# Expert results gated in their blocks, put back by plain stores and gathered by token in one batch of a four-layer kernel on one Trainium2 core

## The edit

A sorted row has two more columns, the token's two gates. In a block DVE picks the row's gate by the kind of its expert (`dest`) and multiplies it in as it copies the result from PSUM (`take_y`). Results of batch 0 are stored block by block in sorted order by plain transfers on SyncE's queue (`store_y`); in batch 1's blocks 3 to 10, and eight more at the end, GpSimd gathers them by token with 32 indirect reads (`get_y`). Batch 1's results are put back as before. `finish` is two plain additions of 128x512, `ln4` has two sets of statistics, the side tiles stand at blocks 7, 10 and 12 of batch 1, and the fourth tile of batch 0 comes last of all. Tiles at the end have buffers of their own, so that their loads wait for less.

```diff
-ROW = P + 2
+ROW = P + 4
...
+        stats = {k: [v] for k, v in stats.items()}
+        stats["ln4"].append((sb("bnln5", [P, CH, 6]), sb("mvln5", [P, CH, 2]), sb("rstdln5", [P, CH])))
+        shift = {k: [v] for k, v in shift.items()}
+        shift["ln4"].append(sb("shiftln5", [P, CH]))
-        gate = [sb(f"gate{b}", [P, 2, TC]) for b in range(NB)]
...
+        ORDER = (0, 1, 2, 4, 5, 6, 7, 3)
+        TURN = {u: r for r, u in enumerate(ORDER)}
+        SUM_AT = {NBK + 7: 0, NBK + 10: 1, NBK + 12: 2}
         did, didf = [sb(f"did{b}", [P, CH], U32) for b in range(RD)], sb("didf", [P, CH])
+        gsel, gdif = [sb(f"gsel{b}", [P, CH]) for b in range(RD)], sb("gdif", [P, CH])
         yl = [v.rearrange("p k (c q) -> p k c q", c=CH) for v in
-              (xs[0][:, :, :], xs[1][:, :, :], h0[:, 0:2, :], h0[:, 2:4, :])]
+              (xs[0][:, :, :], xs[1][:, :, :], h0[:, 0:2, :], xT_sb[:, 0:2, :], h0[:, 2:4, :], xs[0][:, :, :],
+               xs[1][:, :, :], h0[:, 0:2, :])]
...
-        s_ln = {k: (Steps(sem(f"s_{k}"), (2 * CH if k == "ln4" else 1) + CH + (CH - 1)),
+        s_ln = {k: (Steps(sem(f"s_{k}"), (2 if k == "ln4" else 1) + CH + (CH - 1)),
...
+        def kept(n):
+
+            if n < NBK:
+                return s_yst[n % RY], 16 * (n // RY + 1)
+            return s_ysc[n % RY], 16 * CH * len(range(n, NBK - 1, -RY))
...
-                    sp_.wait_ge(s_did, n - 1)
+                    sp_.wait_ge(s_gsel, n - 1)
+                if n >= NBK + 2:
+                    sp_.wait_ge(s_did, n - 1 - NBK)
                 sp_.dma_start(xg[n % 2][:], xs_d[b].rearrange("(n p c) r -> n p c r", p=P, c=CH)[j, :, :, :]).then_inc(s_xg[n % 2], 16)
...
+            def store_y(n):
+
+                sp_.wait_ge(s_ysb, n + 1)
+                sp_.dma_start(ys_d[0].rearrange("(n p c) q -> n p c q", p=P, c=CH)[n, :, :, :], ysb[n % RY]).then_inc(s_yst[n % RY], 16)
+
             def back(u):
 
                 b, i = divmod(u, NT // NB)
-                sp_.wait_ge(s_yg, 2 * NT)
-                for k in range(RY):
-                    sp_.wait_ge(s_ysc[k], 16 * CH * (((b + 1) * NBK + RY - 1 - k) // RY))
-                if u >= 4:
-                    sp_.wait_ge(s_ln["ln4"][0].sem, s_ln["ln4"][0].per * (u - 4) + 2 * CH)
-                sp_.dma_start(yl[u % 4], ys_d[b][0:2 * T, :].rearrange("(s p c) q -> p s c q", s=2, p=P)
-                              [:, :, CH * i:CH * (i + 1), :]).then_inc(s_yl[u % 4], 16)
+                for n in range(NB * NBK - RY, NB * NBK):
+                    sp_.wait_ge(*kept(n))
+                if u >= 5:
+                    sp_.wait_ge(s_ln["ln4"][0].sem, s_ln["ln4"][0].per * TURN[u - 5] + 2)
+                sp_.dma_start(yl[u], ys_d[b][0:2 * T, :].rearrange("(s p c) q -> p s c q", s=2, p=P)
+                              [:, :, CH * i:CH * (i + 1), :]).then_inc(s_yl[u - 4], 16)
 
             def store(u):
-                sp_.wait_ge(s_norm["ln4"], u + 1)
-                sp_.dma_start(out[:, CH * u:CH * (u + 1), :], o_sb[u % 4]).then_inc(s_out[u % 4], 16)
+                r = TURN[u]
+                sp_.wait_ge(s_norm["ln4"], r + 1)
+                sp_.dma_start(out[:, CH * u:CH * (u + 1), :], o_sb[r % 4]).then_inc(s_out[r % 4], 16)
 
             for b in range(NB):
                 last = NBK * (b + 1)
@@ -495,17 +518,17 @@
                     e = load_up(n)
                     if n + 2 < last:
                         load_x(n + 2)
+                    if 3 <= n < NBK + 3:
+                        store_y(n - 3)
                     load_down(n, e)
-                    for u in range(NT // NB):
-                        if n == NBK + 6 + 2 * u:
-                            back(u)
-                        if n == NBK + 9 + 2 * u:
-                            store(u)
+                    if n - 4 in SUM_AT and n < last - 1:
+                        store(SUM_AT[n - 4])
+            store(1)
+            store(2)
             for u in range(NT // NB, NT):
                 back(u)
-            for u in range(NT // NB - 1, NT - 1):
+            for u in ORDER[3:]:
                 store(u)
-            store(NT - 1)
             for k in range(4):
                 sp_.wait_ge(s_out[k], 16 * NT // 4)
...
-            bn, mv, _ = stats[k]
-            if t >= 1:
-                dve.wait_ge(s_ln[k][2], 4 * t)
+            sets = len(stats[k])
+            bn, mv, _ = stats[k][t % sets]
+            if t >= sets:
+                dve.wait_ge(s_ln[k][2], 4 * (t + 1 - sets))
...
-            bn, mv, rstd = stats[k]
+            sets = len(stats[k])
+            (_, mv, rstd), sh = stats[k][t % sets], shift[k][t % sets]
             L, r, per = nc.gpsimd, s_ln[k][2], 4
             pool.wait_ge(s_ln[k][1], t + 1)
-            if t >= 1:
-                pool.wait_ge(s_norm[k], t)
+            if t >= sets:
+                pool.wait_ge(s_norm[k], t + 1 - sets)
             L.tensor_scalar(rstd[:], mv[:, :, 1], EPS, None, ALU.add).then_inc(r, 1)
-            L.tensor_scalar(shift[k][:], mv[:, :, 0], -1.0, None, ALU.mult).then_inc(r, 1)
+            L.tensor_scalar(sh[:], mv[:, :, 0], -1.0, None, ALU.mult).then_inc(r, 1)
             pool.wait_ge(r, per * t + 1)
             L.tensor_tensor(rstd[:], rstd[:], half[:], ALU.pow).then_inc(r, 1)
             pool.wait_ge(r, per * t + 3)
-            L.tensor_tensor(shift[k][:], shift[k][:], rstd[:], ALU.mult).then_inc(r, 1)
...
-            st.then(dve, V.reciprocal, gate[b][:, 0, :], den[:])
-            yield
-            st.then(dve, V.tensor_tensor, gate[b][:, 1, :], e2[:], gate[b][:, 0, :], ALU.mult)
+            st.then(dve, V.reciprocal, x3[b][:, :, P + 2], den[:])
+            yield
+            st.then(dve, V.tensor_tensor, x3[b][:, :, P + 3], e2[:], x3[b][:, :, P + 2], ALU.mult)
...
                         keep(TC // 2 + q - QA - 2, ps[7])
                     if q == QS + 1:
                         sorter_act(act, 1)
-                    u, at = divmod(n - NBK - 8, 2)
-                    if 0 <= u < NT // NB - 1 and at == 0 and f == 2:
-                        ln_act(act, "ln4", u, o_sb[u % 4])
+                    if n - 2 in SUM_AT and f == 2:
+                        r = TURN[SUM_AT[n - 2]]
+                        ln_act(act, "ln4", r, o_sb[r % 4])
...
-            for u in range(NT // NB - 1, NT):
-                ln_act(act, "ln4", u, o_sb[u % 4])
+            for u in ORDER[3:]:
+                ln_act(act, "ln4", TURN[u], o_sb[TURN[u] % 4])
...
-                    dve.wait_ge(s_did, n)
+                    dve.wait_ge(s_gsel, n)
                 if n >= RD:
-                    dve.wait_ge(s_ysc[(n - RD) % RY], 16 * CH * ((n - RD) // RY + 1))
-                V.tensor_scalar(didf[:], xg[n % 2][:, :, P], kb[b][:, j:j + 1], float(T), ALU.not_equal, ALU.mult
-                                ).then_inc(s_did0, 1)
-                dve.wait_ge(s_did0, n + 1)
-                V.tensor_tensor(did[n % RD][:], didf[:], xg[n % 2][:, :, P + 1], ALU.add).then_inc(s_did, 1)
+                    dve.wait_ge(s_ysb, n + 1 - RD)
+                mine, kind = xg[n % 2][:, :, P], kb[b][:, j:j + 1]
+                V.scalar_tensor_tensor(out=gdif[:], in0=mine, scalar=kind, in1=xg[n % 2][:, :, P + 3],
+                                       op0=ALU.not_equal, op1=ALU.mult).then_inc(s_gdif, 1)
+                V.scalar_tensor_tensor(out=gsel[n % RD][:], in0=mine, scalar=kind, in1=xg[n % 2][:, :, P + 2],
+                                       op0=ALU.is_equal, op1=ALU.mult).then_inc(s_gdif, 1)
+                if b == 1:
+                    if n >= NBK + 1:
+                        dve.wait_ge(s_did, n - NBK)
+                    V.tensor_scalar(didf[:], mine, kind, float(T), ALU.not_equal, ALU.mult).then_inc(s_did0, 1)
+                dve.wait_ge(s_gdif, 2 * (n + 1))
+                V.tensor_tensor(gsel[n % RD][:], gsel[n % RD][:], gdif[:], ALU.add).then_inc(s_gsel, 1)
+                if b == 1:
+                    if n >= NBK + RD:
+                        dve.wait_ge(*kept(n - RD))
+                    dve.wait_ge(s_did0, n + 1 - NBK)
+                    V.tensor_tensor(did[n % RD][:], didf[:], xg[n % 2][:, :, P + 1], ALU.add).then_inc(s_did, 1)
                 yield
...
                 dve.wait_ge(s_yt, n + 1)
                 if n >= RY:
-                    dve.wait_ge(s_ysc[n % RY], 16 * CH * (n // RY))
+                    dve.wait_ge(*kept(n - RY))
                 if n == 0:
                     dve.wait_ge(s_scan, NT)
-                V.tensor_copy(ysb[n % RY], ps4[5]).then_inc(s_ysb, 1)
+                dve.wait_ge(s_gsel, n + 1)
+                V.tensor_tensor(ysb[n % RY], ps4[5], gsel[n % RD][:, :].unsqueeze(2).to_broadcast([P, CH, P]), ALU.mult
+                                ).then_inc(s_ysb, 1)
...
             def finish(u):
                 b, i = divmod(u, NT // NB)
-                st, y, o = s_ln["ln4"][0], yl[u % 4], o_sb[u % 4]
-                st.begin(u)
```

(67 more changed lines are left out.)

## What the kernel has to compute

```python
x = _layernorm(x + _L0_attn_ref(...))   # Mamba2 scan
x = _layernorm(x + _L0_ffn_ref(...))    # 8 experts of 64
x = _layernorm(x + _L1_attn_ref(...))   # (q x^T) x
x = _layernorm(x + _L1_ffn_ref(...))    # below: E=8, F=512, C=128, K=2
...
router_logits = x_flat @ router_w.T
router_probs = softmax(router_logits)
expert_weights, expert_indices = top_k(router_probs, K)
expert_weights = expert_weights / (sum(expert_weights, -1) + 1e-09)
for e in range(E):
    w_e = sum(where(expert_indices == e, expert_weights, 0.0), -1)
    h = relu(x_flat @ w1[e].T + b1[e])
    y = h @ w2[e].T + b2[e]
    out = out + w_e[:, None] * y
```

## Baseline

| what | before |
|---|---|
| median of 3 runs | 698.48 us (697.55 to 698.96) |
| the profiled execution | 695.06 us, span 693.3 us |
| PE busy | 524.9 us (76%) |
| DVE busy | 432.9 us (62%) |
| POOL busy | 375.8 us (54%) |
| ACT busy | 369.5 us (53%) |
| chain that ended last: PE, POOL, issue, DVE, ACT | 38%, 23%, 14%, 12%, 7% |
| `put_y` (L1788), in the chain | 12% of the span |

### One profiled run, no edit

How to read it: one execution, slowest core, us unless ns; L and a number is a source line. 1 busy time by engine, 2 the same in 40 slices (tenths; PEclk the granted TensorE clock), 3 DMA queues, 4 the chain that set the end, 5 groups by cost and what they waited for, 6 DMA issues and landing times.

```text
span 693.3 us, 9090 instructions
## 1 busy us (share of the span) xinstructions
PE 524.9 (76%) x2614; PEld 407.8 (59%) x2614; DVE 432.9 (62%) x1196; ACT 369.5 (53%) x735; POOL 375.8 (54%) x454
## 2 busy tenths in 40 slices
PE   4659799999999987867768888999308998767400
PEld 3536668676867675756457656887106885645300
DVE  4757988888888886673413788666104666654342
ACT  4254464757575755421305845988206895766402
POOL 1174652746455546528740753777774566446632
PEclk9578788999999998985557989999757999998855
DMA  7220423233231404001125435886127786653141
GB/s 230 69 92 21 156 60 121 55 125 81 80 108 69 145 32 135 5 5 42 49 90 168 152 121 158 249 255 194 49 92 252 228 273 203 220 175 133 38 163 45
DMA packets 30479, 85.61 MB, mean 123 GB/s; under 512 B 6880, under 2 KB 7280, under 8 KB 29056
## 3 DMA queue, kind: packets, MB, share of 16 engines
q1 hardware_dynamic: 24544, 72.92, 33.3%
q0 software_dynamic: 5888, 12.14, 5.0%
HBM read 61.37 MB, written 30.60 MB: 133 GB/s over the span
## 4 chain that ended last, share of the span: by engine, by line
PE 38%; POOL 23%; issue 14%; DVE 12%; ACT 7%; DMA 3%; SPq 0%; DVEq 0%; POOLq 0%; ACTq 0%
POOL y_back L1788 12%; PE ps L890 6%; POOL x_sorted L1779 4%; PE ps L394 3%; PE ps L827 3%; ACT x L554 2%; PE ps L395 2%; PE ps L396 2%; PE ps L795 2%; PE ps L768 2%; DVE acc L1335 2%; POOL rstdln L546 2%; PE ps L1063 1%; PE ps L909 1%; PE ps L891 1%
## 5 line engine op out<-in xcount | busy, mean ns | idle before, releaser
L1788 POOL DMA_INDIRECT y_back<-z,did x80 | 83.4, 1042 | 67.5 <-DVE z L1539 46.6
L1779 POOL DMA_INDIRECT x_sorted<-x,pos x64 | 62.4, 975 | 27.5 <-issue 18.8
L1581 DVE TENSOR_TENSOR x_lo<-acc,x_hi 128x512 fp32r<-128x512 f32 x60 | 41.1, 685 | 44.3 <-ACT x_hi L1243 44.3
L1335 DVE SCALAR_TENSOR_TENSOR acc<-raw,convw_sb,acc 128x512 f32<-128x512 f32 x72 | 60.9, 849 | 6.5 <-ACT raw L1107 5.2
L554 ACT ACTIVATE x<-x,shiftln,rstdln 128x128 f32<-128x128 f32 x80 | 32.9, 487 | 43.5 <-POOL shiftln L548 43.5
L394 PE MATMUL ps<-wst,stage 128*128 128x512 f32 x120 | 53.0, 442 | 1.1 <-ACT h_hi L1243 1.1
L1788 POOL DMA_INDIRECT y_back<-E,did x40 | 41.8, 1046 | 22.0 <-issue 11.1
L395 PE MATMUL ps<-wst,stage 128*128 128x512 f32 x120 | 50.4, 420 | 0.0
L396 PE MATMUL ps<-wst,stage 128*128 128x512 f32 x120 | 50.4, 420 | 0.0
L890 PE MATMUL ps<-Wu_sb,h 128*128 128x128 f32 x256 | 43.9, 324 | 5.2 <-DVE h L1446 5.2
L1529 DVE TENSOR_TENSOR wst<-ps,wst 128x512 fp32r<-128x512 f32 x30 | 20.6, 685 | 37.7 <-ACT wst L1214 37.7
(11 more groups left out here) (270 smaller groups left out, 1569.7 us busy)
## 6 DMA issues: line engine op xcount, KB each, us to landing
stage<-w_split SPq DMA_DIRECT2D x60, 512.0 KB, 4.6
w_split<-wst SPq DMA_DIRECT2D x8, 1024.0 KB, 9.8
xg<-x_sorted SPq DMA_DIRECT2D x30, 260.0 KB, 3.5
x_sorted<-in_pad SPq DMA_DIRECT2D x6, 1040.0 KB, 8.7
wraw<-in_w1T SPq DMA_DIRECT2D x8, 256.0 KB, 8.3
wraw<-in_w2T SPq DMA_DIRECT2D x8, 256.0 KB, 9.6
x_sb<-in_x SPq DMA_DIRECT2D x8, 256.0 KB, 3.3
xs<-y_back SPq DMA_DIRECT2D x4, 512.0 KB, 5.6
```

What stands on the lines that cost most here:

```text
L1335: s_tap.inc(V.scalar_tensor_tensor(out=a, in0=raw[:, i, k:k + TILE], scalar=convw_sb[:, i, k:k + 1], in1=a, op0=ALU.mult, op1=ALU.add))
L1581: V.tensor_tensor(h1_lo[i], h1[i], h1_hi[i].bitcast(F32), ALU.subtract).then_inc(s_hlo, 1)
L1779: L.indirect_dma_start(xs_d[b][:, :], bass.IndirectOffsetOnAxis(ap=pos[b][:, k, c:c + 1], axis=0), x3[b][:, c, :], None).then_inc(s_scat, 16)
L1788: L.indirect_dma_start(ys_d[b][:, :], bass.IndirectOffsetOnAxis(ap=did[n % RD][:, c:c + 1], axis=0), ysb[n % RY][:, c, :], None).then_inc( ...
```

## Expected

GpSimd was taken to bound batch 1: first results near 500, 107 us of transfers, some 8 us of waits, last put-back near 615 instead of 660. Sum: 698.5 - 45 - 3 = 650 us, range 634 to 668.

## Measured

The edit saved 4.4% of the run time.

The changed kernel takes 666.81 us (664.03 to 669.73, median of 4 runs) against 698.72 us before: a ratio of 0.956, 95% interval 0.953 to 0.9591. The profiled execution took 667.91 us with a span of 666.1 us.

A forecast was written before the change was run, and what follows sets the result against it.

The forecast's parts named there:

- the second gain that the forecast counted: Inside batch 1: SyncE no longer stops for finished tiles; with the earlier start, last put-back issued near 615 instead of 660.
- The earlier start of batch 1: Change of batches: GpSimd's sort, freed of 60 put-backs, ends before TensorE's batch 0; batch 1 starts near 492, 27 us gained.
- GpSimd bounds batch 1 after the change: Batch 1's blocks: GpSimd's put-backs and gathers, (60 + 24) x 1.27 = 107 us, set the pace.
- The size of that stage: Batch 1: first results near 500, 107 us of transfers, some 8 us of waits, last put-back near 615.
- SyncE no longer stops for a finished tile: Batch 1's blocks: SyncE's stops in nearly every second block, which made batch 1 slower than its pace asks, go away.
- The tail: After the last put-back, 660.0 to 693.3 before: keeps its length despite eight gathers (10 us) and five tiles instead of four.
- The strongest case against: Batch 1's three tiles: late gathers stall DVE and TensorE 18 us or more each, tail 10 longer, 705 us; slower 0.02.

## Afterwards

### Why the prediction was right: 650 us forecast, 667 us measured, within the range

**The main cause of the measured outcome** is that batch 0's results no longer go back through GpSimd. Before, GpSimd started an indirect transfer every 1.27 us, put-backs of batch 0 and the sort of batch 1 in turn, and TensorE waited for the sort from 491.7 to 519.4 us. The kernel before with only this part of the change (plain stores, no gathers, all else as it was, the output of batch 0 not right) took 661.96 us, ratio 0.950; the whole change took 666.81 us, ratio 0.956. All other parts, with the gathers that make the output right, cost a little more than they save.

The forecast had this cause and its size. That the time fell within the range, by 1.2 us, is in part the width of the range: one of four executions (669.73 us) lay above it, and the second gain that the forecast counted, 18 us inside batch 1, did not come.

**The earlier start of batch 1: right.** Forecast: batch 0 through near 489, batch 1 at 492 instead of 519. Measured: batch 0 through at 491.7 before, first product of batch 1 at 491.3 instead of 519.4. The count of TensorE's matmuls (199 in 40 us, 32 a block, then 51) was enough to say when batch 0 ends. A block's put-back cost GpSimd four starts of 1.27 us; the plain store costs SyncE's queue one issue of 0.33 to 0.42 us. The Trainium skill, "DMA: Bandwidth & Descriptors", section "SWDGE vs HWDGE vs iDMA", offers a reason: plain transfers from SyncE or ACT have their descriptors made by hardware, while on GpSimd a core computes them in software. The numbers here agree with it, though no run puts the same transfer on both.

**GpSimd bounds batch 1 after the change: right in kind.** Without the 24 gathers in the blocks the changed kernel took 644.96 us, 21.9 us less; between 530 and 573 us GpSimd never idled more than the 0.30 to 0.32 us between two transfers.

**The size of that stage: wrong, and this is the whole miss.** The forecast had first results near 500, then 107 us of transfers and 8 us of waits, so the last put-back at 615. It came at 635.1. Two terms were too small:

- The first block. From its first product to its first put-back batch 1 took 23.9 us and not some 8, so the first put-back came at 515.2, 15 us late. The kernel before shows nearly the same, 21.2 us, in rows that the forecast did not use. Part of it is late weights (the block's second weights are asked for only at 494.9 us, since on SyncE's queue they stand behind the third block's rows) and TensorE's clock, which fell (granted 0.84 from 487 to 509 us). With those weights asked for ahead of the rows the distance was 17.4 us and the kernel about 5 us faster (660.51 us). These 17.4 us are still twice what was forecast; that they are the pipeline's depth is not shown.
- The waits. 84 transfers at 1.27 us are 107 us; they took 121, so 14 us of waits and norms where 8 were forecast. GpSimd waited for DVE's results in the first and in the last blocks, 1.4 to 1.7 us each time, and spent 1.8 us on each side tile's norm (a side tile is one of the three tiles of 512 tokens of batch 0 that are summed and normed during batch 1's blocks). By these rows some 5 us are waits for DVE and some 6 us the norms, as an estimate; the rest are transfers that took up to 1.4 us in place of 0.96.

**"SyncE no longer stops for a finished tile": right that the side tiles had cost much, wrong in who paid.** The trace before shows SyncE's stores waiting 9.1 us, three times. With batch 0's results stored plainly (661.96 us), moving these stores behind the last block changed nothing (663.41 us). Moving ACT's norm and its store one block later gave 15 us (647.01 us). The store waited because ACT waited; ACT waited 4.4 us at each tile for scales that stood on GpSimd behind four put-backs, and TensorE stood still for ACT 14.8 us in all. Around such a tile two blocks took 20.7 us where two others took 13.

**What the gathers cost.** The changed kernel puts the norm two blocks after the sum and not one. Without its gathers, TensorE hardly waits, and batch 1 takes 99.4 us from first to last put-back, against 119.4 before. The move of the norm alone was worth 15 of such 20 us in the kernel with the plain stores; no run divides the rest among the plain sums, the wider spacing of the side tiles and the second set of statistics. The gathers then took 20.5 us back: DVE waited 5.3, 3.0 and 6.4 us at the three side tiles for gathered rows to land, and TensorE 14.7 us for DVE in these places; ACT waited again for scales, 3.5 and 3.7 us at two of the tiles. One set of stalls was exchanged for another. That is why the length of batch 1 did not change, and why the forecast, which counted a gain of 18 us here (45 - 27), came out 17 us too low.

**The tail: nearly right.** Forecast unchanged at 33.3 us, measured 31.0. The forecast's sum takes off 3 us more and names nothing for it (698.5 - 45 - 3); the tail happens to be 2.3 us shorter. Two sets of statistics are worth 6 us (with one set the changed kernel took 672.59 us; 4.0 us a tile instead of 2.4). Against that stand a fifth tile and the eight gathers: the first tile's statistics were done on DVE by 644.3 us, and GpSimd was free for them at 646.4 us.

**The strongest case against** was that late gathers stall DVE, and through it TensorE, by 18 us or more at each side tile. It came in kind and not in size: the stalls are there at all three tiles, 3.0 to 6.4 us each, and from first to last put-back the changed kernel loses 20.5 us to all 24 gathers, not 54.

### What to carry to other kernels

When two batches share an engine that only issues transfers, find what the next batch's first load waits for, and take from that engine whatever has another way, even if the same rows must be fetched irregularly later: what matters is when they must be. Side work put into a pipeline needs distance between its steps on different engines, and the distance is measured by what stands queued ahead of each step: one block between the sum and the norm stalled ACT 4.4 us at each tile behind four put-backs, and two blocks still stalled it 3.5 and 3.7 us once gathers stood in GpSimd's queue as well. Where two engines wait in a row, moving the second one's step, here the store, gained nothing while the first still waited. And a stage's start is not the start of the engine that bounds it: read the fill of the pipeline, first product to first result, from a place in the trace where it happens.

### What the runs showed of the hardware that was not expected

- A wait of 4.4 us in TensorE at the change of batches cost more than itself. The timeline of TensorE after, in order: the last products before the wait, and the first ones behind it.

```profile
495.50 0.40 PE L411 MATMUL ps<-wst,stage 128*128 128x512 f32 x1
495.73 0.40 PE L412 MATMUL ps<-wst,stage 128*128 128x512 f32 x1
500.52 0.77 PE L1039 MATMUL ps<-x_hi,stage 128*128 128x512 f32 x1 [4.39 <-issue]
...
501.51 0.63 PE L1042 MATMUL ps<-x_lo,stage 128*128 128x512 f32 x1
501.93 0.63 PE L410 MATMUL ps<-wst,stage 128*128 128x512 f32 x1
```

  Products of 512 columns start 0.43 us apart instead of 0.23, and do so until 506.2 us: the lower of the two levels, 1.2 GHz. The granted clock was 0.84 from 487 to 509 us, and 1.00 from 484 to 506 us in the kernel with the weights ahead, where no such wait stood. The Trainium skill, "TensorE: Matmul & The Clock Gate", section "What's actually happening", says that idleness throttles the array to half rate and activity releases it; the trace agrees.
- A copy from PSUM and a multiply by a broadcast gate cost DVE the same, 0.68 us for 128x512 in both kernels: the gates came into the blocks for nothing but three small operations a block, 0.22, 0.22 and 0.16 us.
- The span goes on after the last store's issue has ended, and not equally long: 7.1 us before, 3.2 us with the plain stores alone, 5.8 us after. No run says why.
